# First input loaded alone, identity products about the weights' transposes, later statistics behind the first rope, last parts written over seventeen steps

### What does this kernel compute?

```python
x = L0_attn_x                                   # (8, 512, 128) f32
xn = layernorm(x)                               # over the last axis, eps 1e-5
qkv = (xn @ w_qkv).reshape(B, S, 3, 16, 8)      # 16 heads of 8
Q, K, V = rope(qkv[:, :, 0]), rope(qkv[:, :, 1]), qkv[:, :, 2]
attn = softmax(where(causal, einsum('bqhd,bkhd->bhqk', Q, K) * 8 ** -0.5, -1e9))
s = einsum('bhqk,bkhd->bqhd', attn, V).reshape(B, S, 128) @ w_proj + b_proj
wg, wu, wd = (w.astype(f32) / 127 for w in (w_gate, w_up, w_down))   # int32 weights, hidden 384
g = silu((silu(xn @ wg.T) * (xn @ wu.T)) @ wd.T)
out = x + s * g
```

### Which lines change?

The input is loaded in five transfers, the first of one batch. The constants move from ScalarE's queue to SyncE's, behind the weights. Weights are dequantised and turned one at a time, the third after the first pair of products; TensorE multiplies the identity by itself seven times ahead of the weights' transposes and twice behind the first input's. VectorE normalises half of the first input. The copies that make wqk go to GpSimd. The statistics of batches 2 to 7 are formed in smaller groups, the last of them in batches 1 and 2, with Sqrt in batches 0, 1 and 2. The eighteen late writes are spread over steps 2 to 16, with SyncE's loop starting at batch 5 instead of 3. The diff, cut to its core:

```diff
-LAST_WRITES = (0, 0, 0, 2, 4, 6, 8, 9, 9, 11, 13, 15, 18)
+WRITE_BATCHES = 5
+LAST_WRITES = (0, 0, 0, 2, 4, 6, 6, 8, 9, 11, 11, 12, 13, 15, 15, 16, 17, 18)
...
+X_RUNS = ((0, 1), (1, 2), (2, 4), (4, 6), (6, 8))
+IDLE_PRODUCTS = (7, 2)
...
+        W_BANKS = (bank[2], bank[3], bank[1])
...
@@ sync (DMA queue) @@
             def load_x(i):
-                sp.dma_start(x_all[:, 8 * i:8 * i + 8, :], x_v[:, 8 * i:8 * i + 8, :]).then_inc(x_in[i], 16)
+                first, last = (TB * b for b in X_RUNS[i])
+                sp.dma_start(x_all[:, first:last, :], x_v[:, first:last, :]).then_inc(x_in[i], 16)
 
             load_x(0)
-            sp.dma_start(wi[:, 0, :, :], w_gate...).then_inc(wi_in, 16)
-            sp.dma_start(wi[:, 1, :, :], w_up...).then_inc(wi_in, 16)
-            sp.dma_start(wi[:, 2, :, :], w_down...).then_inc(wi_in, 16)
+            sp.dma_start(wi[:, 0, :, :], w_gate...).then_inc(wi_in[0], 16)
+            sp.dma_start(wi[:, 1, :, :], w_up...).then_inc(wi_in[1], 16)
             load_x(1)
-            for dst, src in ((wqkv[:, :], w_qkv), (wp[:, :], w_proj),
+            sp.dma_start(wi[:, 2, :, :], w_down...).then_inc(wi_in[2], 16)
+            sp.dma_start(wqkv[:, :], w_qkv).then_inc(wqkv_in, 16)
+            load_x(2)
+            for dst, src in ((cosT[:, :], cos_t), (idh[:, :], ident_h), *(four parts of sinT)):
+                sp.dma_start(dst, src).then_inc(consts_in, 16)
+            load_x(3)
+            for dst, src in ((wp[:, :], w_proj),
                              (bias[:, :], b_proj...)):
                 sp.dma_start(dst, src).then_inc(consts_in, 16)
-            load_x(2)
-            load_x(3)
+            load_x(4)
...
-                if not isinstance(b, int) and g == 3:
+                if isinstance(b, int) and b == WRITE_BATCHES - 1 and g == 3:
                     sp.wait_ge(parts_written, 144 * B)
...
-            attention_steps(sp, step, 3)
+            attention_steps(sp, step, WRITE_BATCHES)
@@ gpsimd @@
-            pool.wait_ge(consts_in, 9 * 16)
+            pool.wait_ge(wqkv_in, 16)
+            (the sixteen tensor_copy of wqkv to wqk, .then_inc(wqk_ready, 1))
+            pool.wait_ge(consts_in, 8 * 16)
@@ scalar @@
             act.dma_start(idf[:, :], ident_f).then_inc(idf_in, 16)
-            for dst, src in ((cosT[:, :], cos_t), (idh[:, :], ident_h), *(four parts of sinT)):
-                act.dma_start(dst, src).then_inc(consts_in, 16)
...
-            deviation(0, 2, 1)
+            deviation(0, 1, 1)
...
             def batch(b, first, final=False):
                 normed(b)
+                if first:
+                    deviation(1, 2, 2)
+                elif isinstance(b, int) and b < 3:
+                    deviation(2 * b, (4, B)[b - 1], b + 2)
                 if not first:
                     outer_gate(b - 1)
...
-            normalise_in(0)
+            normalise_in(0, range(2))
             batch(0, True)
-            deviation(2, B, 2)
@@ vector @@
-            gather(0, 2)
-            statistics(0, 2)
-            dve.wait_ge(wi_in, 48)
-            for w in range(3):
-                nc.vector.tensor_scalar(wf[:, w, :, :], wi[:, w, :, :], 1.0 / 127.0, None, ALU.mult).then_inc(wf_ready, 1)
-            invert(0, 2, 1)
-            for w, dst in enumerate((wgT, wuT, wdT)):
-                (wait wT_done, copy bank[2 + w] to dst)
+            gather(0)
+            statistics(0, 1)
+            weights(0)
+            weights(1)
+            invert(0, 1, 1)
+            dve.wait_ge(norm_set, 1)
+            for u in range(2, TB):
+                nc.vector.tensor_scalar(xn[:, u, :], x_all[:, u, :], rstd[:, u:u + 1], offset[:, u:u + 1],
+                                        ALU.mult, ALU.add).then_inc(xn_first, 1)
+            turned_weights(0)
+            turned_weights(1)
+            gather(1)
+            statistics(1, 2)
+            weights(2)
+            invert(1, 2, 2)
...
                 hidden(b, 0)
+                if b == 1:
+                    gather(4)
+                if b == 2:
+                    invert(4, B, 4)
                 hidden(b, 1)
+                if b == 1:
+                    statistics(4, B)
+                    dve.wait_ge(pool_prep, PREPARED)
+                    for t in (pick, fall):
+                        nc.vector.tensor_copy(t[HALF:P, :, :], t[0:HALF, :, :]).then_inc(mask_ready, 1)
                 rest_of(b - 1)
...
-            (the sixteen copies to wqk and the two of pick and fall stood here)
-            for c in range(HC):
-                gather(2 * c + 2, 2 * c + 4)
-                hidden(0, c)
-            statistics(2, B)
+            gather(2)
+            hidden(0, 0)
+            turned_weights(2)
+            hidden(0, 1)
+            statistics(2, 4)
+            hidden(0, 2)
+            dve.wait_ge(consts_in, 8 * 16)
             rope(0)
-            invert(2, B, 2)
+            invert(2, 4, 3)
+            gather(3)
@@ tensor @@
             pe.wait_ge(idf_in, 16)
-            pe.wait_ge(wf_ready, 3)
-            for w in range(3):
+            def idle_products(count):
+                for _ in range(count):
+                    nc.tensor.matmul(bank[7][:, 0:P], idf[:, :], idf[:, :], start=True, stop=True)
+            idle_products(IDLE_PRODUCTS[0])
+            def turn_weights(w):
+                pe.wait_ge(wf_ready, w + 1)
                 for c in range(HC):
-                    last = nc.tensor.transpose(bank[2 + w][:, c * P:(c + 1) * P], wf[:, w, c, :], idf[:, :])
+                    last = nc.tensor.transpose(W_BANKS[w][:, c * P:(c + 1) * P], wf[:, w, c, :], idf[:, :])
                 last.then_inc(wT_done, 1)
+            turn_weights(0)
+            turn_weights(1)
+            pe.wait_ge(xn_first, 2)
...
@@ products(b), after the first up product @@
+                    if c == 0 and isinstance(b, int) and b == 0:
+                        turn_weights(2)
...
             transpose_in(0)
+            idle_products(IDLE_PRODUCTS[1])
             products(0)
```

More of the change, by code:

```diff
@@ L140, in attn_ffn_block @@
         bank = [*(t[:, :] for t in low), *(t[:, r, :] for t in m_ps for r in range(ROW_TILES)), o_ps[:, :]]
-        idf_in, consts_in, wi_in, x_in = sem("idf_in"), sem("consts_in"), sem("wi_in"), [sem(f"x_in{i}") for i in range(4)]
+        idf_in, consts_in, wi_in, x_in = sem("idf_in"), sem("consts_in"), [sem(f"wi_in{w}") for w in range(3)], [sem(f"x_in{i}") for i in range(5)]
+        wqkv_in, wqk_ready, xn_first = sem("wqkv_in"), sem("wqk_ready"), sem("xn_first")
         dve_prep, pool_prep, mask_ready = sem("dve_prep"), sem("pool_prep"), sem("mask_ready")
@@ L276, in load_x @@
             def load_x(i):
-                sp.dma_start(x_all[:, 8 * i:8 * i + 8, :], x_v[:, 8 * i:8 * i + 8, :]).then_inc(x_in[i], 16)
+                first, last = (TB * b for b in X_RUNS[i])
+                sp.dma_start(x_all[:, first:last, :], x_v[:, first:last, :]).then_inc(x_in[i], 16)
             load_x(0)
-            sp.dma_start(wi[:, 0, :, :], w_gate.rearrange("(c p) k -> p c k", p=P)).then_inc(wi_in, 16)
-            sp.dma_start(wi[:, 1, :, :], w_up.rearrange("(c p) k -> p c k", p=P)).then_inc(wi_in, 16)
-            sp.dma_start(wi[:, 2, :, :], w_down.rearrange("p (c k) -> p c k", c=HC)).then_inc(wi_in, 16)
+            sp.dma_start(wi[:, 0, :, :], w_gate.rearrange("(c p) k -> p c k", p=P)).then_inc(wi_in[0], 16)
+            sp.dma_start(wi[:, 1, :, :], w_up.rearrange("(c p) k -> p c k", p=P)).then_inc(wi_in[1], 16)
             load_x(1)
-            for dst, src in ((wqkv[:, :], w_qkv), (wp[:, :], w_proj),
+            sp.dma_start(wi[:, 2, :, :], w_down.rearrange("p (c k) -> p c k", c=HC)).then_inc(wi_in[2], 16)
+            sp.dma_start(wqkv[:, :], w_qkv).then_inc(wqkv_in, 16)
+            load_x(2)
+            for dst, src in ((cosT[:, :], cos_t), (idh[:, :], ident_h),
+                             *((sinT[HALF * i:HALF * (i + 1), f, :], sin_t[HALF * f:HALF * (f + 1)])
+                               for f in range(2) for i in range(2))):
+                sp.dma_start(dst, src).then_inc(consts_in, 16)
+            load_x(3)
+            for dst, src in ((wp[:, :], w_proj),
                              (bias[:, :], b_proj.rearrange("(o d) -> o d", o=1).broadcast_to([P, D]))):
                 sp.dma_start(dst, src).then_inc(consts_in, 16)
-            load_x(2)
-            load_x(3)
+            load_x(4)
             for r in range(ROW_TILES):
@@ L307, in parts_there @@
                 if not isinstance(b, int) or b < B - 1:
-                    wait_apart(sp, parts_written, b * 144, wi_in, 48)
-                wait_apart(sp, lo_ready, b + 1, wi_in, 48)
+                    wait_apart(sp, parts_written, b * 144, idf_in, 16)
+                wait_apart(sp, lo_ready, b + 1, idf_in, 16)
             def write_parts(b):
@@ L327, in load_aug @@
                 bb, slot = b + g // NG, g % NG
-                wait_apart(sp, e_done, b * (TILES * NG) + TILES * (g - NG + 1), wi_in, 48)
```

(80 more changed lines are left out.)

### Where does the old version spend its time?

The page is one execution under the profiler, slowest core; times in us unless marked ns, Lnnn a source line. Parts: engine busy times, 40 slices in busy tenths (PEclk is TensorE's granted clock), DMA queues, the critical chain, the costliest instruction groups (busy, mean ns, idle before and its releaser), DMA issues.

```text
span 330.2 us, 10856 instructions
## 1 busy us (share of the span) xinstructions
PE 303.3 (92%) x3445; PEld 161.3 (49%) x3445; DVE 266.4 (81%) x365; ACT 249.1 (75%) x502; POOL 190.1 (58%) x353
## 2 busy tenths in 40 slices
PE   0599999999999999999999989999999999999872
PEld 0456774563655744444454445544544454544331
DVE  2788675778988899999999888999999999997002
ACT  1449555365545699998999779999999989999931
POOL 5003435616603178999856765685685685685743
PEclk9999999999999999999999999999999999999999
DMA  7900078866350714644555454254144244252112
GB/s 199 276 4 0 2 192 179 204 174 159 92 152 4 191 52 113 180 133 119 165 155 146 139 157 132 57 166 141 54 157 142 64 146 137 79 148 71 39 32 64
DMA packets 40001, 39.77 MB, mean 120 GB/s; under 512 B 7926, under 2 KB 29862, under 8 KB 39974
## 3 DMA queue, kind: packets, MB, share of 16 engines
q1 hardware_dynamic: 39222, 38.54, 42.8%
q10 hardware_dynamic: 752, 0.89, 1.0%
HBM read 20.43 MB, written 18.58 MB: 118 GB/s over the span
## 4 chain that ended last, share of the span: by engine, by line
PE 71%; SPq 11%; DMA 5%; DVE 4%; issue 3%; ACT 3%; POOL 2%; POOLq 0%; DVEq 0%; ACTq 0%
PE o_ps L1049 18%; PE bank L1006 11%; PE m_ps L1029 10%; PE bank L952 5%; PE m_ps L1025 5%; PE m_ps L971 4%; PE m_ps L978 4%; SPq L333 4%; SPq L304 3%; SPq L341 2%; DMA PT<-in_w_down 2%; PE m_ps L986 2%; PE o_ps L978 2%; PE m_ps L984 2%; PE bank L993 2%
## 5 line engine op out<-in xcount | busy, mean ns | idle before, releaser
L713 ACT ACTIVATE PT<-bank 128x512 f32<-128x512 f32 x320 | 167.1, 601 | 14.8 <-PE bank L1006 13.0
L492 POOL TENSOR_SCALAR_AFFINE_SELECT PT<-PT 128x512 f32<-128x512 f32 x128 | 79.7, 638 | 44.4 <-ACT PT L713 44.4
L1006 PE MATMUL bank<-QA,KA 51*128 51x384 bf16 (+3 forms) x512 | 97.3, 298 | 2.3 <-DMA QA<-mT 1.1
L1049 PE MATMUL o_ps<-PT,Vb 128*32 128x512 f32 (+3 forms) x1024 | 88.4, 441 | 0.2 <-issue 0.2
L813 DVE TENSOR_REDUCE rmax<-m_ps 128x2 f32<-128x1024 f32 x64 | 75.7, 1221 | 7.9 <-PE m_ps L1029 6.0
L1029 PE MATMUL m_ps<-KA,QA 48*128 48x384 bf16 (+3 forms) x512 | 75.7, 296 | 0.0
L815 DVE TENSOR_REDUCE rmax<-m_ps 128x2 f32<-128x768 f32 x64 | 61.1, 954 | 5.7 <-PE m_ps L1029 5.4
L1025 PE MATMUL m_ps<-fall,pick 64*128 64x128 bf16 (+1 forms) x640 | 56.6, 208 | 3.7 <-DMA KA<-scratch 2.9
L1006 PEld LDWEIGHTS bank<-QA,KA 51*128 51x128 bf16 x512 | 39.3, 94 | 39.3 <-ACT PT L713 26.0
L1025 PEld LDWEIGHTS m_ps<-fall,pick 64*128 64x128 bf16 x640 | 28.9, 94 | 25.7 <-issue 8.8
L444 POOL TENSOR_TENSOR parts<-rest,parts 128x1024 bf16<-128x1024 f32 (+1 forms) x8 | 19.7, 2465 | 35.7 <-ACT parts L630 35.7
(11 more groups left out here) (103 smaller groups left out, 371.0 us busy)
## 6 DMA issues: line engine op xcount, KB each, us to landing
QA<-scratch SPq DMA_DIRECT2D x64, 96.0 KB, 2.6
KA<-scratch SPq DMA_DIRECT2D x64, 96.0 KB, 2.6
stage<-ropc SPq DMA_DIRECT2D x14, 256.0 KB, 2.1
scratch<-parts SPq DMA_DIRECT2D x8, 384.0 KB, 3.9
scratch<-parts SPq DMA_DIRECT2D x16, 192.0 KB, 3.7
scratch<-parts SPq DMA_DIRECT2D x24, 128.0 KB, 2.6
x_all<-in_x SPq DMA_DIRECT2D x4, 512.0 KB, 9.1
scratch<-parts SPq DMA_DIRECT2D x8, 256.0 KB, 3.5
```

What stands on the lines that cost most here:

```text
L492: nc.gpsimd.affine_select(out=blk, in_=blk, compare_op=ALU.is_ge, fill=0.0, base=0, pattern=[[0, GH], [1, P]], channel_multiplier=-1).then ...
L713: nc.scalar.activation(dst, src, ACT.Exp, scale=SCALE).then_inc(exp_done, 1)
L1006: last = nc.tensor.matmul(at("exp", g, k)[:, col:col + S - P * j], KA[at_row:at_row + rows, g, h // 2, P * j:P * (j + 1)], QA[at_row:at_ro ...
L1049: last = nc.tensor.matmul(bank[O_BANK][32 * c:32 * c + 32, P * j:S], Vb[:, j, half, c, gl, :], PT[:, gg % 2, c, KEY_COL[j]:KEY_COL[j] + S ...
```

### What were the times without the change?

| | before |
|---|---|
| median of 3 runs, us | 335.63 (334.88 to 336.46) |
| the profiled execution's own time, us | 331.9 |
| its span, us | 330.2 |
| PE busy | 303.3 us, 92% of the span |
| DVE busy | 266.4 us, 81% |
| ACT busy | 249.1 us, 75% |
| POOL busy | 190.1 us, 58% |
| mean granted TensorE clock, share of full | 0.998 |

### What was expected?

Two stretches were taken to bound the kernel: the front before TensorE's steady products, and attention's steps delayed by queued writes. 335.6 - 4.4 (front) - 2.1 (late writes) = 329.1 us, range 325.8 to 332.8.

### Faster or slower?

The edit saved 3.1% of the run time.

The kernel after the change takes 323.77 us, the median of 4 runs (322.9 to 325.19), against 335.31 us before (334.88 to 336.46, 4 runs): a ratio of 0.9692, 95% interval 0.9612 to 0.9772, or about 10.3 us by the ratio (7.6 to 13.0) and 11.5 by the medians. The span of the profiled execution went from 330.2 to 321.1 us. The 329.1 us forecast, and the lower end of its range, 325.8, lie above what was measured.

What follows compares the result with a forecast made beforehand.

Steps and rivals of the forecast that it cites:

- the front: Kernel's stretch up to the first products: earlier start plus faster pace less two costs, 4.6 + 0.9 - 1.1 = 4.4 us gained.
- The start: Before the first product, at 14.60 us: smaller first input transfer, two weights and shared normalising take off 4.6 us.
- The pace of the first products: First two products on TensorE, 2.07 us against 1.02 later: identity products start TensorE early and win back 0.9 us.
- The two costs of the front: Third weight's transposes among the products lose 0.6 us; statistics and mask copies ahead of batch 1's hidden products lose 0.5.
- The two extra table loads of ScalarE: On ScalarE: the two added table loads fit its slack, so no time was charged for them.
- The late writes: Attention steps 7 to 12: 2.55 us of queue delay; one write in step 11, at most two elsewhere, brings 2.1 back.
- The feared delay of steps 13 to 16: Way to slower: step 12 stays late and steps 13 to 16 each lose 1.8 us, giving 338.4 us; slower had chance 0.04.

### Why the direction was right and the size too small

The main cause of the gain is the front: with the earlier start and the identity products, attention's first step begins 6.42 us earlier in the profiled executions, and the new front with the old table of late writes took 326.88 us, 0.9796 of the kernel before. The second cause is the new table of late writes: alone in the kernel before it brought 2.9 us (1.5 to 4.4), and putting the old one back into the changed kernel cost 3.1; in the trace of that kernel 1.4 us were the price of a fall of TensorE's clock behind the stall.

- **The start, forecast at 4.6 us, was right.** The first product moved from 14.60 to 9.92 us, 4.68. That it fits so closely is in part luck: the normalised tiles were there at 8.00 us instead of the 8.5 forecast, while the input's transposes and their copy took 1.87 us instead of 1.5. Loading two batches at once again, or putting the third weight back in front, each put the normalised tiles 1.2 us later; the first product came about 0.75 us later, because the transposes ran at full pace there (0.63 us instead of 1.09). With the constants back on the second queue the tiles were normalised 0.07 us later: that move has next to no part in it. Which of the other steps (statistics of one batch, the normalised tiles shared by two engines, fewer transposes in front) carries how much of the rest was not tried.
- **The pace of the first products was mis-sized: forecast 0.9 us, measured about 2.05.** Of the terms, this is the one that failed most. The forecast counted only the first product, whose two passes took 2.07 us before, where later ones take 1.02. The second took 1.91 us and the third 1.22: from the start of the first to the start of the fourth it was 4.63 us (14.60 to 19.23), where three products at full pace take 2.57. Behind seven identity products they ran at nearly full pace from the first pass. The second product of batch 1 came 6.40 us earlier (22.09 against 28.49); 4.68 of that is the start, 0.33 was lost to the third weight's transposes, and 2.05 is the pace. Without the identity products batch 1's products began 2.74 us later and the kernel took 326.8 us, 3.0 more. The Trainium skill, "TensorE: Matmul & The Clock Gate", section "What's actually happening", says that the throttled state is the default and that activity releases it; by that rule the seven products have to come before the real ones, and this trace agrees: nearly full pace at 9.92 us with them, half pace until about 15.7 without.
- **The two costs of the front were too high: forecast 1.1 us, measured 0.33.** The third weight's transposes among the products cost 0.33 us instead of 0.6. The statistics put ahead of batch 1's hidden products cost nothing: TensorE's products follow each other there with no pause. The two extra table loads of ScalarE (1.28 us each) were hidden, as forecast.
- **The late writes, forecast at 2.1 us, brought 2.66 in the profiled executions, but that pair flatters them.** With one write in step 11 instead of three, steps 11 and 12 went from 14.14 to 12.40 us, and steps 1 to 10 gained 0.9. In the five later traces of kernels with the new table, steps 11 and 12 took 12.9 to 13.5 us and steps 1 to 12 together 1.3 to 2.5 us less than before; in four of them TensorE waited 0.48 to 0.64 us for KA in step 12 again. So 2.1 was a fair size. The feared delay of steps 13 to 16, which now carry writes too, did not come: from step 13 on both kernels take equally long.
- **The sum was taken from the wrong base.** The terms came from one execution with a span of 330.2 us, but were subtracted from a median of 335.6, as though every execution spent the same time in the same places. Of the 5.3 us between the forecast and the measured time, 2.6 lie in the terms; even with all of them as measured, 9.1 us, the sum would have been 326.5, still 2.7 too long. In nineteen executions of the kernel before that were timed later the spans were 330.2 to 334.9 us (median 332.9), so the one that was read was as short as the shortest. The four of the changed kernel had 321.1 to 323.4 (median 322.0), and the one read was again the shortest, but by less. The mean granted clock does not tell such executions apart: the one that was read had 0.998, another of 330.2 us had 0.992. Where the longer executions lost their time was not traced, and the cause stays open. Two candidates were seen. In the new front with the old table, the stall of step 12 was followed by a fall of the granted clock to 0.50 for about four microseconds. In the traces without the identity products and with the new table alone, the clock fell during the last products, which then took 0.6 us longer. The new table alone in the kernel before still spread from 328.61 to 332.73 us in nine of its ten runs, so the table does not explain all of the spread.

### What carries over to other kernels?

At the start of a kernel two things are paid apart: when the first product can begin, and at what pace it and those behind it run; products on data that is there early buy the second while the first is waited for. In a queue that works in order, look for the step in which extra transfers stand before a load that the next step needs: spreading them cost nothing here in the steps that took them over. Before subtracting terms read in one trace from a median, compare that execution's time with those of the others.

### What did the runs show of the hardware?

The column of the granted clock read 1.00 from 14.60 to 18.17 us in the kernel before, while the two products there took 3.57 us where the same ones take 1.72 later. At this kernel's start only the lengths of the products showed the half pace. The Trainium skill, "TensorE: Matmul & The Clock Gate", section "Seeing it yourself", warns that the clock's trace events have been seen to be unreliable; the trace agrees for the start of the kernel, while after a pause in its middle, with the new front and the old table, the column did show a fall to 0.50.

That fall came after two short pauses, 1.39 and 0.54 us with little work between them; in the profiled execution of the kernel before, the pauses in the same place were 1.06 and 0.54 us, and the clock stayed at 1.00. So such a stall may cost TensorE nothing more, or as it did here about 1.4 us more: 0.8 in the products with V right behind it (1.69 us instead of 0.89) and 0.6 in the step after that, which took 6.82 us at a mean clock of 0.87, where it takes 6.2 us at 1.00.

The clock can also fall in a kernel's last products, which come after pauses of about 0.7 and 1 us: in two of the eight traces, without the identity products and with the new table alone, they took 1.63 and 1.70 us at half clock, in the others 1.08.
